# Selective scan in 1024-step tiles: C rows repeated by DMA, a quarter of the B products on GpSimd, sums added to y by TensorE

**Profiler page.** One profiled execution on the slowest core, in us unless ns is written; L12 is line 12 of the kernel. 1 busy time (PEld: TensorE's weight loads), 2 busy tenths in 40 slices (PEclk: granted clock), 3 DMA queues, 4 the chain that ended last, 5 costly groups with the idle time before them and its releaser, 6 DMA issues.

```text
span 14194.3 us, 167779 instructions
## 1 busy us (share of the span) xinstructions
PE 12121.3 (85%) x33072; PEld 4032.2 (28%) x33072; DVE 13140.7 (93%) x15420; ACT 9032.2 (64%) x12707; POOL 8995.4 (63%) x7108
## 2 busy tenths in 40 slices
PE   7888888888888898888888888888898888888887
PEld 2222332223322233222332223222233222322223
DVE  7999889997999978999799997999969999799997
ACT  5666566665666646666566665666646666566664
POOL 4777457774577735777457773677735777367773
PEclk9999999999999979999999999999979999899998
DMA  0000000000000000000000000000000000000000
GB/s 15 1 0 0 9 5 1 0 0 9 5 0 0 0 9 5 1 0 0 9 5 0 0 0 9 5 0 0 1 9 5 0 0 0 9 5 1 0 0 9
DMA packets 7779, 49.00 MB, mean 3 GB/s; under 512 B 2908, under 2 KB 3452, under 8 KB 3862
## 3 DMA queue, kind: packets, MB, share of 16 engines
q1 hardware_dynamic: 7030, 41.33, 0.8%
HBM read 28.74 MB, written 12.58 MB: 3 GB/s over the span
## 4 chain that ended last, share of the span: by engine, by line
issue 46%; POOL 33%; PE 13%; DVE 5%; POOLq 2%; ACT 1%; DVEq 0%; SPq 0%; DMA 0%; ACTq 0%
POOL cp L1251 29%; POOL both L1233 3%; PE ps L420 3%; DVE ps L1016 1%; DVE h L1029 1%; PE ps L572 1%; PE ps L571 1%; PE ps L556 1%; POOL dt L1223 1%; DVE ps L977 1%; PE ps L612 1%; PE ps L415 1%; POOLq L1249 1%; PE ps L545 1%; PE ps L546 1%
## 5 line engine op out<-in xcount | busy, mean ns | idle before, releaser
L1251 POOL TENSOR_TENSOR cp<-h,cp 128x512 f32<-128x512 f32 x6144 | 7924.9, 1293 | 3160.7 <-DVE h L1029 3126.7
L1029 DVE TENSOR_TENSOR_SCAN h<-da,h,ps 128x512 f32<-128x512 f32 x5376 | 6820.0, 1269 | 6.9
L753 ACT ACTIVATE da<-both,a_neg 128x512 f32<-128x512 f32 x6144 | 4423.8, 721 | 3433.3 <-DVE h L1029 3144.1
L1016 DVE TENSOR_TENSOR ps<-both,ps 128x512 f32<-128x512 f32 x6144 | 4147.3, 675 | 173.1 <-PE ps L472 135.3
L495 PE MATMUL ps<-cp,ident 128*128 128x512 f32 x8192 | 4227.6, 597 | 0.0
L472 PE MATMUL ps<-stack,sel_b 96*128 96x512 bf16 x6144 | 2410.7, 393 | 1798.1 <-DVE h L1029 1679.6
L760 ACT COPY cp<-ps 128x1024 f32<-128x1024 f32 x3072 | 3050.0, 993 | 63.1 <-PE ps L482 63.1
L497 PE MATMUL ps<-cp,fold 128*64 128x512 f32 x4096 | 2218.2, 624 | 16.2 <-POOL cp L1251 15.1
L472 PEld LDWEIGHTS ps<-stack,sel_b 96*128 96x128 bf16 x6144 | 590.1, 96 | 5663.0 <-DVE h L1029 5545.7
L482 PE MATMUL ps<-stack,sel_c 96*128 96x512 bf16 x6144 | 1870.3, 386 | 10.4 <-ACT cp L760 10.3
L495 PEld LDWEIGHTS ps<-cp,ident 128*128 128x128 f32 x8192 | 1591.3, 196 | 175.8 <-issue 15.8
(11 more groups left out here) (147 smaller groups left out, 7117.7 us busy)
## 6 DMA issues: line engine op xcount, KB each, us to landing
both<-in_x SPq DMA_DIRECT2D x8, 1536.0 KB, 9.6
h<-in_x SPq DMA_DIRECT2D x8, 1536.0 KB, 6.5
out<-h SPq DMA_DIRECT2D x8, 1536.0 KB, 5.1
y<-in_conv_w SPq DMA_DIRECT2D x1, 864.0 KB
sel_b<-in_sel_b SPq DMA_DIRECT2D x1, 576.0 KB
sel_c<-in_sel_c SPq DMA_DIRECT2D x1, 576.0 KB
xb<-in_w SPq DMA_DIRECT2D x2, 144.0 KB
wx<-in_wx SPq DMA_DIRECT2D x1, 256.0 KB
```

The costliest lines, as they stand in the source:

```text
L753: act.activation(da[:, u % 3, :], delta[:, par, int(u >= U0), :], ACT.Exp, scale=a_neg[:, tile.k, u:u + 1]).then_inc(da_ready, 1)
L1016: dve.tensor_tensor(bank(BB + u % 3), du[:, par, int(u >= U0), :], bank(BB + u % 3), ALU.mult).then_inc(mult_done, 1)
L1029: dve.tensor_tensor_scan(scan_order(h[:, u, :], tile.k), scan_order(da[:, u % 3, :], tile.k), scan_order(bank(BB + u % 3), tile.k), 0.0 if ...
L1251: pool.tensor_tensor(c_, h[:, u, :], c_, ALU.mult).then_inc(p_done, 1)
```

**Starting point.**

| what the page shows | value |
|---|---|
| median of three runs | 14155.22 us |
| the profiled execution's own time (its span) | 14194.3 us |
| VectorE (DVE) busy | 13140.7 us (93%), 15420 instructions |
| TensorE (PE) busy | 12121.3 us (85%) |
| ScalarE (ACT) busy | 9032.2 us (64%) |
| GpSimd (POOL) busy | 8995.4 us (63%), of which 116.9 us are casts outside the scan stage |
| load of one image, 1536 KB, to its landing | 6.5 us into `h`, 9.6 us into `both` |
| data moved by DMA, mean | 3 GB/s |

**Computes.**

```python
def _selective_scan(xs, delta, A, Bs, Cs, Dk):
    ...
    def step(h, inp):
        ul, dl, Bl, Cl = inp
        dA = jnp.exp(dl[..., None] * A)
        h = dA * h + (dl * ul)[..., None] * Bl[:, :, None, :]
        y = jnp.einsum('bkdn,bkn->bkd', h, Cl)
        return (h, y)
    _, ys = lax.scan(step, h0, (u_t, d_t, B_t, C_t))
    y = ys.transpose(1, 2, 3, 0)
    return y + xs * Dk[None, :, :, None]
...
x_dbl = jnp.einsum('bkdl,kcd->bkcl', xs, x_proj_w)
dts, Bs, Cs = x_dbl[:, :, :DT_RANK], x_dbl[:, :, DT_RANK:DT_RANK + D_STATE], x_dbl[:, :, DT_RANK + D_STATE:]
dts = jnp.einsum('bkrl,kdr->bkdl', dts, dt_proj_w)
delta = jax.nn.softplus(dts + dt_proj_b[None, :, :, None])
...
y = (y1 + y2 + y3 + y4)      # the four orders, each turned back to image order
```

**Change tried.** A tile now has 1024 steps, so one image has 16 tiles of 24 units, and each operation of the stage works on 1024 columns (two PSUM banks). The projection (`proj`) is stored to DRAM once per tile, and a DMA repeats each row of C over 128 partitions into a ring of eight buffers; TensorE's repeats of C and ScalarE's copies are gone. In each fourth unit (`u % 4 == 2`) the row of B comes by DMA too, and GpSimd makes its product with `du` (`new_state`); ScalarE writes that unit's decay into PSUM. States are kept in a ring of four, and ScalarE saves their last column (`keep_states`). `earlier_y` lets TensorE put the earlier `y` (or the skip term) into the sum, and `take_y` is a copy on ScalarE. `delta` and `du` have one buffer for each half where they had two. The first projection of the next image stands after the feed-forward loop.

```diff
-NP = U // 2
+NP = U // 4
+NV = U - NP
...
+def is_p(u):
+    return u % 4 == 2
...
+            def spread(dst, tile, row, u, loaded):
+                if u < U0:
+                    sp.dma_start(dst, bc[tile.s % 2, row + u].partition_broadcast(P)).then_inc(loaded, 16)
...
+            def load_c(b, tile, u):
...
+                if tile.s * U + u >= CR:
+                    sp.wait_ge(y_summed, b * PER["y_summed"] + tile.s * U + u - CR + 1)
+                spread(cp[:, u % CR, :], tile, NS, u, c_loaded[u % CR])
...
+                def earlier_y(tile, half):
...
+                        pe.matmul(ps[rows, YB + q, :], w_, tile_of(buf, rows, tile.k, tile.pos, q, 2),
+                                  start=True, stop=False)
...
-                def copy_c(tile, u):
-                    act.wait_ge(c_ready, b * PER["c_ready"] + tile.s * NP + u // 2 + 1)
...
+                    if is_p(u):
+                        act.wait_ge(scan_done, b * PER["scan_done"] + tile.s * U + u)
+                        act.activation(pair(2 * x_pair(u)), src, ACT.Exp, scale=scale).then_inc(dp_ready, 1)
...
+                def take_y(tile, half):
...
+                    act.copy(tile_of(y1 if half else y0, rows, tile.k, tile.pos),
+                             shaped(pair(YB, DH if half else P), tile.k)).then_inc(y_taken, 1)
...
+                    if g >= HR:
+                        dve.wait_ge(p_done, b * PER["p_done"] + g - HR + 1)
...
+                for tile in tiles:
+                    nxt = tiles[tile.s + 1] if tile.s + 1 < TILES else None
+                    for a in range(0, U, 4):
+                        mult(tile, a)
+                        mult(tile, a + 1)
+                        scan(tile, a)
+                        scan(tile, a + 1)
+                        mult(tile, a + 3)
                         if nxt is not None:
+                            if a == 8:
+                                low(b, nxt)
+                            if a == 16:
+                                finish_delta(b, nxt, 0)
+                        scan(tile, a + 2)
+                        scan(tile, a + 3)
+                    if nxt is not None:
+                        finish_delta(b, nxt, 1)
...
+                def new_state(tile, u):
...
+                    x_ = bp[:, n % BR, :]
+                    pool.tensor_tensor(x_, du[:, half_of(u), :], x_, ALU.mult).then_inc(xp_ready, 1)
...
+                    for v in range(U):
                         product(tile, v)
...
+                        if nxt is not None:
+                            if v == 7:
+                                rests(b, nxt)
+                            if v == 18:
+                                delta_x(b, nxt, 0)
+                            if v == 23:
+                                delta_x(b, nxt, 1)
+                        t, u = unit(tile.s * U + v + 3)
+                        if t is not None and is_p(u):
+                            new_state(t, u)
```

More of the change, by code:

```diff
@@ L42 @@
 RT = T // WW
+TS = 1024
+NTS = L // TS
+RTS = TS // WW
+TILES = K * NTS
 NDT = 4 * R + 2
@@ L45 @@
 U = U0 + U1
-NP = U // 2
+NP = U // 4
+NV = U - NP
+UNITS = TILES * U
+HR, DR, BR, CR = 4, 3, 2, 8
 J = L // P
@@ L55, with half_of, v_index, x_pair @@
 XMAX = 88.0
-BB, CB, YB, MB = 0, 3, 5, 7
+MB, YB = 4, 6
+def half_of(u):
+    return int(u >= U0)
+def is_p(u):
+    return u % 4 == 2
+def v_index(u):
+    return 3 * (u // 4) + min(u % 4, 2)
+def x_pair(u):
+    g = u // 4 % 2
+    return (g, 1 - g, 1 - g, g)[u % 4]
+def loads_before(u, ring):
+    return sum(16 * (1 + half_of(w)) for w in range(u % ring, u, ring))
+C_TILE = loads_before(U, CR)
+P_UNITS = [u for u in range(U) if is_p(u)]
+def b_loads_before(n):
+    return sum(16 * (1 + half_of(P_UNITS[q])) for q in range(n % BR, n, BR))
+B_TILE = b_loads_before(len(P_UNITS))
+def summed_at(v):
+    if v < U0 // 2:
+        return v + 5
+    if v < U0:
+        return v + 4
+    return v + 5 if v < U0 + U1 // 2 else v + 4
 PE_TAPS, EDGE_TAPS, DVE_TAPS = [0, 2, 6, 8], [1, 7], [4, 3, 5, 1, 7]
@@ L300, in bass_vmamba_attn_ffn, with __init__, unit @@
         class Tile:
[L303 to L331, removed]
+            def __init__(self, s):
+                self.s, self.k, self.i = s, s // NTS, s % NTS
+                self.pos = self.i if self.k < 2 else (NTS - 1) - self.i
+                self.first, self.last = self.i == 0, self.i == NTS - 1
+                self.carries = (self.k * (NTS - 1) + self.i) * (U // 2)
+        tiles = [Tile(s) for s in range(TILES)]
+        start = tiles[0]
+        def unit(g):
+            return (tiles[g // U], g % U) if 0 <= g < UNITS else (None, None)
         block = ctx.enter_context(nc.Block())
@@ new lines, in image @@
+            def image(b, more):
+                store_bc(b, start)
+                for g in range(-2, UNITS):
+                    t, u = unit(g + 2)
+                    if t is not None and is_p(u):
+                        load_b(b, t, u)
+                    t, u = unit(g)
+                    if t is not None:
+                        load_c(b, t, u)
+                        if u == 12 and t.s + 1 < TILES:
+                            store_bc(b, tiles[t.s + 1])
+                sp.wait_ge(y_summed, b * PER["y_summed"] + UNITS)
@@ L432, in project @@
             def project(m, tile):
-                if tile.first and tile.k == 0:
-                    pe.wait_ge(conv_act, m * PER["conv_act"] + 2)
+                if tile.s == 0:
+                    pe.wait_ge(conv_act, m * PER["conv_act"] + 16)
                     pe.wait_ge(in_copied, m * PER["in_copied"] + 16)
@@ L439, in project, with project_dt @@
                     pe.wait_ge(delta_ready, m * PER["delta_ready"] + tile.s * 2)
[L440 to L445, removed]
+                for q in range(2):
+                    pe.matmul(bank(MB + q), wx0[:, tile.k, :], tile_of(xa, slice(0, P), tile.k, tile.pos, q, 2),
+                              start=True, stop=False)
+                    mm = pe.matmul(bank(MB + q), wx1[:, tile.k, :],
+                                   tile_of(xb, slice(0, DH), tile.k, tile.pos, q, 2), start=False, stop=True)
+                mm.then_inc(proj_ready, 1)
+            def project_dt(m, tile, half):
                 if half == 0:
@@ L452, in project_dt @@
                 rows, cols = slice(96, 96 + NDT), slice(half * P, (half + 1) * P)
[L453 to L458, removed]
+                for q in range(2):
+                    src = stack[rows, tile.s % 2, q * T:(q + 1) * T]
+                    pe.matmul(bank(MB + q), wdt1[rows, tile.k, cols], src, start=True, stop=False)
+                    mm = pe.matmul(bank(MB + q), wdt2[rows, tile.k, cols], src, start=False, stop=True)
@@ L459, in _, with spread_b @@
+                mm.then_inc(dt_ready, 1)
             project(0, start)
-            project_dt(0, start, 0, 0)
-            project_dt(0, start, 0, 1)
+            project_dt(0, start, 0)
+            project_dt(0, start, 1)
             def image(b, more):
-                def spread_b(tile, par, u):
+                def spread_b(tile, u, freed):
                     if u == 0:
                         pe.wait_ge(stack_ready, b * PER["stack_ready"] + tile.s + 1)
[L470 to L484, removed]
-                def sum_y(tile, u):
[L488 to L491, removed]
-                    pe.wait_ge(p_done, b * PER["p_done"] + tile.s * U + u + 1)
[L493 to L497, removed]
-                    m.then_inc(y_summed, 1)
[L500 to L520, removed]
-                def body(tile, par, nxt):
-                    for v in range(FIRST, U + FIRST):
@@ new lines, in spread_b @@
+                    if freed is not None:
+                        pe.wait_ge(scan_done, b * PER["scan_done"] + freed + 1)
+                    for q in range(2):
+                        m = pe.matmul(bank(2 * x_pair(u) + q), sel_b[:, u, :],
+                                      stack[0:96, tile.s % 2, q * T:(q + 1) * T], start=True, stop=True)
+                    m.then_inc(b_ready, 1)
+                def earlier_y(tile, half):
+                    rows = slice(0, DH) if half else slice(0, P)
+                    buf, w_ = ((xb if half else xa, dskip[rows, half, rows]) if tile.k == 0
+                               else (y1 if half else y0, ident[rows, rows]))
+                    for q in range(2):
+                        pe.matmul(ps[rows, YB + q, :], w_, tile_of(buf, rows, tile.k, tile.pos, q, 2),
+                                  start=True, stop=False)
@@ new lines, in sum_y @@
+                def sum_y(tile, u):
+                    half = half_of(u)
+                    if u in (0, U0):
+                        if tile.s * 2 + half > 0:
+                            pe.wait_ge(y_taken, b * PER["y_taken"] + tile.s * 2 + half)
+                        pe.sem_inc(passed, 1)
+                        earlier_y(tile, half)
```

(123 more changed lines are left out.)

331 lines of the change are left out of this document (160 added, 171 removed).

**Forecast.** GpSimd was taken to bound the scan stage: 84 us plus 3 us per tile, sixteen tiles 1392 us, plus 304 us outside, times eight images about 13,570 us. Likeliest was 13,500 us, between 13,000 and 14,100.

**Outcome.** Change in run time: +2.9%.

The changed kernel takes 14609.53 us (median of four runs, 14604.92 to 14611.42), the kernel before 14176.13 us beside it. The ratio is 1.0286 with a 95% interval of 1.0231 to 1.0342: slower by about 430 us, where 13,500 us and faster were forecast.

A forecast was written before the change was run, and what follows sets the result against it.

The forecast's parts named there:

- the forecast's sum: Whole launch: sixteen tiles of 87 us plus 304 us outside the scan stage per image, eight images, about 13,570 us.
- VectorE's work: Scan stage: 24 scans of 2.25 us, 18 multiplies of 1.12 us and 3.5 us, about 78 us per new tile.
- the engine that sets the tile: Scan stage: GpSimd becomes the longer engine, about 84 us per tile, with 2.53 us taken per 1024-column product.
- ScalarE loses the copies of C and TensorE their repeats, so neither binds: Scan stage: with that work removed, neither ScalarE nor TensorE was expected to limit the tile; no time was given.
- the ring of four states and all fixed orders: Scan stage: the state ring and fixed orders should cost another 3 us per tile, making 84 us into 87.
- 10 us per image were added outside the stage: Outside the scan stage: exposed first projection of the next image, in longer pieces, adds about 10 us, giving 304 us.
- The way to the other side: Scan stage: DMA loads at the slower rate take 96 us per tile, about 14,700 us; slower by over 0.3%: 0.12.

**Why the prediction was wrong.**

The main cause: TensorE stands in front of VectorE. It issues its matmuls in program order, and the B rows that VectorE multiplies stand behind a wait for ScalarE's copy of the finished y, behind the next tile's projection and behind the matmuls for the earlier y. VectorE waited 1851 us for B rows, where its idle time there was 173 us before; that uses up nearly all of the 1797 us by which its busy time fell. With nothing but ScalarE's copy moved ahead of its exponentials in two steps, the kernel took 13970 us in place of 14610 us, which is faster than before. With zero-weight matmuls in TensorE's idle gaps as well it took 13573 us and 88.3 us per 1024-step tile, close to the 13,570 us and 87 us of the forecast's sum, which fits that what the forecast lacked lay in TensorE's queue. The Trainium skill says in "PSUM — Partial Sum Buffer", section "Engine vs sequencer instructions", that matmuls start and complete in program order; the trace agrees, with a B row of 0.60 us that starts only at 2112.65, when 12.6 us of other passes before it are through.

Point by point:

- Right, or near: the durations. VectorE's work was put at 78 us per 1024-step tile and measured some 77. GpSimd's was put at 84 and measured 78, as its 1024-column product was taken at 2.53 us and took 2.357. GpSimd was forecast as the engine that sets the tile; it did not, and by its measured work the forecast would have been lower still.
- Wrong, the step that failed: "ScalarE loses the copies of C and TensorE their repeats, so neither binds". TensorE was indeed less busy (37 to 40 us of 50 in the scan stage, 42 before), but busy time does not tell when a matmul comes in its queue. The forecast gave 3 us per tile, without a row for it, to the ring of four states and all fixed orders; VectorE's waits for B rows alone were 14.5 us, and the ring cost VectorE's scans no wait. A tile took 96.4 us, not 87.
- What makes the queue that long was told apart in three parts, which overlap and do not simply add up. The wait for ScalarE's copy: 601 us on TensorE, and 640 us of the time when the copy came earlier. The passes themselves: half of the projection left out, on top of that, saved 485 us. The clock: zero-weight matmuls in the idle gaps, on top of the early copy, saved 397 us (13573 us), and the burst of projection and earlier y in the first of the four orders took 5.9 us in place of 10.4. Before the change TensorE's granted clock in the scan stage was 0.99 to 1.00, with some 42 us busy of 50; with 37 to 40 us and gaps of 1.8 to 5 us it was 0.83 to 0.86 on average. The Trainium skill's "TensorE: Matmul & The Clock Gate", section "What's actually happening", says that "the default state is throttled, and activity releases the throttle"; the filled gaps agree, 0.92 to 0.95 and less time for more work.
- Wrong in size: 10 us per image were added outside the stage. Measured were 14 us at the end (the last eight units' sums, 15.6 us, pile up behind ScalarE's copy of the first half of y) and 18 us at the start (the exposed projection chain in 1024-column pieces).
- The way to the other side was named as the DMA, with 14,700 us. That the time came near it is chance, not this mechanism: GpSimd waited 12 us for DMA in the launch, and its loads of 512 KB landed in 4.4 us (median). Most of GpSimd's idle time in the stage was spent waiting for VectorE's scans (2414 us).

What stays open is how far a better order alone would go. Splitting the projection over four earlier steps cost 181 us (14791 us), and putting it together with the early copy and later earlier-y passes gave 14099 us, worse than the early copy alone; which of these two additions cost the 130 us was not separated.

**What to carry to other kernels.**

When work leaves a busy engine, look at what still stands between it and its inputs: in each in-order queue, list what precedes the instruction that the busy engine needs next, and add the waits of those predecessors, not only their busy time. A handshake on a shared sum buffer belongs early in the order of the engine that empties it; here two moved calls of that copy were worth 640 us of 14610. Where a change lightens TensorE, reckon its remaining bursts at half the clock too (here passes of 0.5 us took 0.9 to 1.0), unless its gaps are as short as they were.

**What was not expected of the hardware.**

- Removing work from TensorE gave almost no time back: without the matmuls that add the earlier y, on top of the early copy, a tile took 91.2 us against 91.5, and a sum behind a longer gap ran at half rate (3.68 us against 1.93 for one unit's sum). The norm stage of that kernel started at a granted clock of 0.50 for 80 us. In the kernel before, the norm stage of two images also ran at 0.50 for its first 80 us, and these images took 1794 us from norm to norm where the others took 1747 to 1757.
- Passes that read columns 64 elements (256 bytes) apart take 0.94 to 0.98 us at a granted clock of 1.00; with columns that lie together they take 0.51 to 0.56 us. At a granted clock of 0.50 both take about 1.03 us, so the full clock was worth little to the strided ones. The Trainium skill's "SBUF — State Buffer", section "Door 1: The DMA port swizzle (why `[64,N]` ≈ `[32,N]`)", says that each access that crosses to a new 16-byte line pays a penalty; the longer passes agree, though no run here varied the step between columns by itself.
- Behind such strided passes the clock fell although the rows show TensorE busy without a gap: in the kernel with zero-weight matmuls behind every sum it was 1.00 from 2500 to 2505 us and 0.50 from 2505 to 2510 us, busy 5.00 us in both.
- GpSimd's 1024-column product takes 2.357 us, less than twice the 1.293 us of 512 columns, while the DMA moves 142 GB/s on average beside it (3 GB/s before).
